# A causal-attention block on one core: the prologue's loads, weight splits, statistics and first attention tiles in another order

**Trace summary.** The page is one execution under the profiler, slowest core; times in us unless marked ns, Lnnn a source line. Parts: engine busy times, 40 slices in busy tenths (PEclk is TensorE's granted clock), DMA queues, the critical chain, the costliest instruction groups (busy, mean ns, idle before and its releaser), DMA issues.

```text
span 626.0 us, 22050 instructions
## 1 busy us (share of the span) xinstructions
PE 581.0 (93%) x7696; PEld 430.4 (69%) x7696; DVE 564.9 (90%) x1821; ACT 537.0 (86%) x1043; POOL 467.9 (75%) x532
## 2 busy tenths in 40 slices
PE   0558999999999999999999999999999999999874
PEld 0125677777777777777777777777777777777653
DVE  7787999899999999899999999899999999889932
ACT  2318999889998899889998899889998899889971
POOL 9004688877888788877887788877887788877983
PEclk9869999999999999999999999999999999999988
DMA  9432344434443344424443244424443344433200
GB/s 270 107 83 53 76 97 105 102 71 104 101 103 84 77 115 104 103 65 108 103 104 89 67 118 103 102 63 111 103 103 83 74 121 103 100 80 96 54 1 18
DMA packets 67598, 58.32 MB, mean 93 GB/s; under 512 B 8608, under 2 KB 67104, under 8 KB 67488
## 3 DMA queue, kind: packets, MB, share of 16 engines
q1 hardware_dynamic: 67488, 56.91, 38.0%
HBM read 4.32 MB, written 2.10 MB: 10 GB/s over the span
## 4 chain that ended last, share of the span: by engine, by line
PE 87%; DVE 7%; issue 2%; ACT 2%; POOL 2%; DMA 0%; POOLq 0%; DVEq 0%; ACTq 0%
PE job L750 29%; PE score L750 23%; PE y L750 17%; PE approx L750 11%; PE job L785 4%; DVE approx L657 1%; PE approx L825 1%; DVE stats L582 1%; POOL p_lo L421 1%; DVE xn L610 1%; DVE qk L627 1%; PE job L801 1%; ACT p L505 1%; DVE w_lo L604 0%; PE job L765 0%
## 5 line engine op out<-in xcount | busy, mean ns | idle before, releaser
L421 POOL TENSOR_TENSOR p_lo<-p,p_hi 128x512 f16<-128x512 f32 x256 | 298.8, 1174 | 125.2 <-ACT p_hi L512 123.6
L657 DVE CUSTOM_DVE_ANT_0 approx<-approx,maskb 128x512 f32<-128x512 f32 (+3 forms) x512 | 241.5, 506 | 14.2 <-PE approx L750 13.9
L505 ACT ACTIVATE p<-score 128x512 f32<-128x512 f32 x320 | 197.4, 617 | 35.5 <-PE score L750 34.1
L512 ACT ACTIVATE p_hi<-p 128x512 f16<-128x512 f32 x320 | 209.2, 654 | 2.0
L750 PE MATMUL score<-stack 128*128 128x128 f16 (+6 forms) x1408 | 209.8, 264 | 0.6 <-ACT p L505 0.6
L750 PE MATMUL y<-v_hi,p_hi 128*128 128x65 f16 x1280 | 149.0, 194 | 4.1 <-POOL p_lo L421 2.2
L750 PE MATMUL y<-v_lo,p_hi 128*128 128x64 f16 x1280 | 149.4, 193 | 0.0
L750 PE MATMUL y<-v_hi,p_lo 128*128 128x65 f16 x1280 | 149.3, 193 | 0.0
L750 PEld LDWEIGHTS y<-v_hi,p_hi 128*128 128x128 f16 x1280 | 120.9, 98 | 21.8 <-issue 5.2
L750 PE MATMUL approx<-stack 128*128 128x512 f16 (+3 forms) x512 | 122.9, 302 | 8.1 <-DMA stack<-qk 3.5
L750 PEld LDWEIGHTS y<-v_lo,p_hi 128*128 128x128 f16 x1280 | 118.5, 98 | 8.6
(11 more groups left out here) (84 smaller groups left out, 959.0 us busy)
## 6 DMA issues: line engine op xcount, KB each, us to landing
stack<-qk SPq DMA_DIRECT2D x384, 128.0 KB, 2.4
xs<-x_dram SPq DMA_DIRECT2D x8, 256.0 KB, 5.6
out_dram<-res SPq DMA_DIRECT2D x8, 256.0 KB, 2.6
stack<-mrow SPq DMA_DIRECT2D x64, 2.0 KB
w_raw<-wqT_dram SPq DMA_DIRECT2D x1, 512.0 KB, 4.7
w_raw<-wkT_dram SPq DMA_DIRECT2D x1, 512.0 KB, 5.9
w_raw<-wvT_dram SPq DMA_DIRECT2D x1, 512.0 KB, 6.9
w_raw<-wo_dram SPq DMA_DIRECT2D x1, 512.0 KB, 8.2
```

What stands on the lines that cost most here:

```text
L421: pool.tensor_tensor(p_lo[:, p % 2, s], p32[:, p % 2, s], p_hi[:, p % 2, s], ALU.subtract).then_inc(p_lo_pool, 1)
L505: nc.scalar.activation(p32[:, p % 2, c * 512:(c + 1) * 512], score_bank[(CH * p + c) % 2][:, :], ACT.Exp, scale=SCALE).then_inc(exp_done, 1)
L512: nc.scalar.activation(p_hi[:, p % 2, c * 512:(c + 1) * 512], p32[:, p % 2, c * 512:(c + 1) * 512], ACT.Copy).then_inc(p_hi_done, 1)
L657: last = V.tensor_tensor_reduce(src[:, at:at + w], src[:, at:at + w], maskb[:, T - w:T], 1.0, LOWEST, ALU.add, ALU.max, mx[:, b, h * TT + ...
```

**Starting point.**

| | kernel before |
|---|---|
| time, median of 3 runs | 627.85 us |
| the profiled execution: its time, its span | 627.75 us, 626.0 us |
| busy over the span: PE, VectorE, ScalarE, GpSimd | 581.0, 564.9, 537.0, 467.9 us |
| chain that ended last, share of the span: PE, VectorE | 87%, 7% |
| first matmul of the transposes of x; first of the projections | 11.76 us; 15.48 us |
| first matmul of the weighted values (y), in the body's first step | 57.45 us |
| 28 batch statistics in one piece, start and length | 21.93 us, 5.42 us |
| last step of `shift` (L598): 4 columns at 6.65 us; 28 columns later, GpSimd idle | 0.97 us; 0.18 us |
| three approximate passes on VectorE, start to end (first two) | 27.35 to 31.18, 35.93 to 39.64 us |
| low part of one q or k job on VectorE (L627) | 0.69 us |
| three f16 matmuls of a job, start of one to start of the next, at full clock | 0.22 us each |

**Reference program.**

```python
xn = _layernorm(x, axis=-1)                # x: 8 x 512 x 128, f32
q = jnp.einsum('ntc,hdc->nhtd', x, w_q)    # here x is xn; 16 heads of 64
k = jnp.einsum('ntc,hdc->nhtd', x, w_k)
v = jnp.einsum('ntc,hdc->nhtd', x, w_v)
a = jnp.einsum('nhtd,nhsd->nhts', q, k) * scale
a = jax.nn.softmax(jnp.where(causal, -jnp.inf, a), axis=3)
attn = jnp.einsum('nhts,nhsd->nthd', a, v).reshape(n, t, -1) @ w_o
s = jnp.einsum('btd,dm->btm', xn, Win) + bin_
h = jax.nn.relu(s[..., None] * W1 + b1)    # 64 units of 16
g = jnp.einsum('btmh,mh->btm', h, W2) + b2
out = x + attn + jnp.einsum('btm,md->btd', g, Wout) + bout
```

**Modification.** Five things are done. The fourteen small loads of the feed-forward weights move from SyncE's queue to GpSimd's, and the mask rows of the stack, which GpSimd wrote from 4.58 us on, are written after those loads and after the first two low parts of the weights; row D of the key mask gets its constant before the copies and not in one memset of the stack behind them. The high and low parts of w_q and w_k, and the low parts of w_v and w_o, are made in halves, each where it is first wanted; w_o's low part and that of `Win` move into the first batch's body. The `qk` buffer has three places for two, through the whole kernel. The statistics of batches 1 to 7 are spread over the prologue in batches, their variances and roots in two groups (batches 1 and 2 early, 3 to 7 at the prologue's end, the last inverses in slot 2 of the body). The jobs V2 and V3 move into the body of batch 0 (slots 0 and 1), and the first scores, exponentials and approximate passes are interleaved with the jobs.

```diff
+        if first and (slot, place) in ((0, 3), (1, 1)):
+            found.append(("V", 2 + slot))
...
-                ("V", 0), ("V", 1), ("V", 2), ("V", 3), ("Q", 4)]
-    APPROX_READ = [("K", 1), ("K", 2), ("V", 1)]
-    APPROX_MADE = [("K", 2), ("K", 3), ("V", 1)]
+                ("V", 0), ("V", 1), ("Q", 4)]
+    EARLY, LATER = (TT, 3 * TT), (3 * TT, NB * TT)
...
+        QB = 3
+        qk = sb("qk", [P, QB, 4, T], f16)
...
+        IDENTITY, WOUT_CLEAR, MX_CLEAR, STACKS_01, ALL_CONSTS = 12, 14, 16, 20, 16 + 2 * SB
...
+            sp.dma_start(w_raw[:, 0, :], wqT).then_inc(w_in[0], 16)
+            sp.dma_start(w_raw[:, 1, :], wkT).then_inc(w_in[1], 16)
+            load_x(1)
+            sp.dma_start(w_raw[:, 2, :], wvT).then_inc(w_in[2], 16)
+            load_x(2)
+            sp.dma_start(w_raw[:, 3, :].rearrange("p (g c) -> p g c", c=C), wo.rearrange("(g p) c -> p g c", p=P)).then_inc(w_in[3], 16)
+            for n in range(3, NB):
...
+                k_jobs = {which: (h + 1, k + 1) for kind, which, k, h, _ in numbered_prologue() if kind == "K"}
+                for p in range(2):
+                    stack_high(p, p, *k_jobs[p])
+                    stack_low(p, p, k_jobs[p][1])
+                stack_high(2, 2, *k_jobs[2])
+                sp.wait_ge(consts, STACKS_01)
+                sp.sem_inc(sp_on, 1)
+                maxima(0, 0)
+                stack_low(2, 2, k_jobs[2][1])
+                stack_high(3, 3, *k_jobs[3])
+                maxima(1, 1)
+                stack_low(3, 3, k_jobs[3][1])
...
+            pool.wait_ge(consts, 12)
+            pool.memset(mask_k[D:D + 1, :], MSC).then_inc(consts, 1)
+            pool.wait_ge(consts, 13)
+            def mask_rows(s):
                 for part, m in ((K_MX, mask_k), (Q_MX, mask_q)):
                     pool.tensor_copy(stack[D:P, s, part, :, :].rearrange("p h (j t) -> p (h j) t", t=P),
                                      m[D:P, :].unsqueeze(1).broadcast_to([P - D, 2 * TT, P])).then_inc(consts, 1)
-            pool.wait_ge(consts, 15 + 2 * SB)
-            pool.memset(stack[D:D + 1, :, K_MX, :, :], MSC).then_inc(consts, 1)
+            pool.dma_start(win_raw[:, :], w_in_dram).then_inc(w_in_ffn, 16)
+            pool.dma_start(bout[:, :], b_out.rearrange("(m o) -> m o", o=1)).then_inc(w_in_ffn, 16)
+            for half in range(2):
+                r = slice(half * M, (half + 1) * M)
+                pool.dma_start(wout_raw[r, :], w_out).then_inc(w_in_ffn, 16)
+                pool.dma_start(w1s[r, :], w1).then_inc(w_in_ffn, 16)
+                pool.dma_start(b1s[r, :], b1).then_inc(w_in_ffn, 16)
+                pool.dma_start(w2s[r, :], w2).then_inc(w_in_ffn, 16)
+                pool.dma_start(bin_[r, :], b_in.rearrange("(m o) -> m o", o=1)).then_inc(w_in_ffn, 16)
+                pool.dma_start(b2s[r, :], b2.rearrange("(m o) -> m o", o=1)).then_inc(w_in_ffn, 16)
+            pool.wait_ge(w_lo_done, 2)
+            pool.memset(wout[:, :, :], 0.0).then_inc(consts, 1)
+            pool.memset(mx[:, :, 2 * TT:P], 0.0).then_inc(consts, 1)
+            pool.memset(v_hi[:, :, :, :, D:VW], 1.0).then_inc(consts, 1)
+            pool.wait_ge(consts, 16)
+            for s in range(SB):
+                mask_rows(s)
+            pool.wait_ge(consts, ALL_CONSTS)
...
+                    if positive(g - QB + 1):
                         for h in range(2):
-                            act.wait_ge(st_in[(which - 2) % SB][h], 32 * uses(n, which - 2))
-                        act.wait_ge(mx_in[(which - 2) % SB], 32 * uses(n, which - 2))
-                    nc.scalar.activation(qk[:, which % 2, QH if kind == "Q" else KH, :], src[:, :], ACT.Copy,
+                            act.wait_ge(st_in[(which - QB) % SB][h], 32 * uses(n, which - QB))
+                        act.wait_ge(mx_in[(which - QB) % SB], 32 * uses(n, which - QB))
+                    nc.scalar.activation(qk[:, g % QB, QH if kind == "Q" else KH, :], src[:, :], ACT.Copy,
...
+                left, right, whole = slice(0, HD // 2), slice(HD // 2, HD), slice(0, HD)
+                root(0, TT, stat_done, 0)
+                weights_high(0, left)
+                weights_high(1, left)
                 for job in numbered_prologue():
                     high(0, *job)
-                    if job[:2] == ("K", 1):
-                        weights_high((2, 3), w_in_vo, 32)
-                        act.wait_ge(w_in_ffn, 16 * 14)
-                        nc.scalar.activation(win_hi[:, :], win_raw[:, :], ACT.Copy, scale=WS).then_inc(w_hi_done, 1)
-                        act.wait_ge(consts, 13)
-                        for half in range(2):
-                            r = slice(half * M, (half + 1) * M)
-                            nc.scalar.activation(wout[r, half, :], wout_raw[r, :], ACT.Copy, scale=WS).then_inc(w_hi_done, 1)
-                    if job[:2] == ("K", 3):
-                        root(TT, NB * TT, stat_steps(TT))
+                    if job[:2] == ("X", 0):
+                        weights_high(0, right)
+                        weights_high(1, right)
+                    if job[:2] == ("Q", 0):
+                        weights_high(2, whole)
+                    if job[:2] == ("K", 0):
+                        weights_high(3, whole)
+                    if job[:2] == ("K", 2):
+                        root(*EARLY, stat_done, stat_steps(TT))
+                    if job[:2] == ("Q", 3):
+                        exp(0, 0, 0)
+                        exp(0, 0, 1)
+                        p_high(0, 0, 0)
+                    if job[:2] == ("V", 0):
+                        exp(0, 0, 2)
+                        p_high(0, 0, 1)
+                        exp(0, 0, 3)
+                        p_high(0, 0, 2)
                     if job[:2] == ("V", 1):
-                        for c in range(2):
-                            exp(0, 0, c)
-                        p_high(0, 0, 0)
-                for c in range(2, CH):
-                    exp(0, 0, c)
-                    p_high(0, 0, c - 1)
-                p_high(0, 0, CH - 1)
+                        exp(0, 0, 4)
+                        p_high(0, 0, 3)
+                        p_high(0, 0, 4)
+                act.wait_ge(w_in_ffn, 16 * 14)
+                nc.scalar.activation(win_hi[:, :], win_raw[:, :], ACT.Copy, scale=WS).then_inc(w_hi_done, 1)
+                act.wait_ge(consts, WOUT_CLEAR)
+                for half in range(2):
+                    r = slice(half * M, (half + 1) * M)
+                    nc.scalar.activation(wout[r, half, :], wout_raw[r, :], ACT.Copy, scale=WS).then_inc(w_hi_done, 1)
+                root(*LATER, later_done, 0)
...
+            def weights_low(w, half):
+                s = slice(half * (HD // 2), (half + 1) * (HD // 2))
+                dve.wait_ge(w_hi_done, 1 + w + 2 * half if w < 2 else 3 + w)
+                V.scalar_tensor_tensor(w_lo[:, w, s], w_raw[:, w, s], WS, w_hi[:, w, s], ALU.mult, ALU.subtract).then_inc(w_lo_done, 1)
...
+                def batch_statistics(n, done):
+                    statistics(n * TT, (n + 1) * TT, done)
+                batch_statistics(0, stat_done)
+                variances(0, TT, stat_done, 0)
+                inverses(0, TT, stat_done, 0, 1)
                 normalise(0)
-                weights_low((0, 1))
+                weights_low(0, 0)
+                weights_low(1, 0)
                 for job in numbered_prologue():
+                    if job[:2] == ("K", 2):
+                        batch_statistics(2, stat_done)
+                    if job[:2] == ("Q", 4):
+                        p_low(0, 0, 0)
                     read(0, *job)
-                    if job[:2] == ("K", 1):
-                        statistics(*rest)
+                    if job[:2] == ("X", 0):
+                        weights_low(0, 1)
+                        batch_statistics(1, stat_done)
+                    if job[:2] == ("Q", 0):
+                        weights_low(1, 1)
+                    if job[:2] == ("K", 0):
+                        weights_low(2, 0)
+                    if job[:2] == ("Q", 1):
+                        weights_low(2, 1)
+                    if job[:2] == ("Q", 2):
+                        maxes(0, 0, 0)
+                        maxes(0, 0, 1)
                     if job[:2] == ("K", 2):
-                        weights_low((2, 3))
-                        dve.wait_ge(w_hi_done, 5)
-                        V.scalar_tensor_tensor(win_lo[:, :], win_raw[:, :], WS, win_hi[:, :], ALU.mult, ALU.subtract).then_inc(w_lo_done, 1)
-                    if job[:2] in APPROX_READ:
-                        p = APPROX_READ.index(job[:2])
-                        for c in range(CH):
-                            maxes(p, p, c)
-                        if p < 2:
-                            max_rows(0, p)
-                        if p == 1:
-                            variances(*rest, done)
+                        maxes(0, 0, 2)
+                        maxes(0, 0, 3)
```

(147 more changed lines are left out.)

19 lines of the change are left out of this document (5 added, 14 removed).

**After the run.** Faster: a run takes 0.59% less time than it did.

The kernel after takes 624.47 us (median of 4 runs, 623.87 to 625.28) against 628.13 us: a ratio of 0.9941, 95% interval 0.9929 to 0.9954. The profiled execution's span is 622.1 us. The gain is 3.7 us where 6.3 were forecast; the time lies in the range.

What follows compares the result with a forecast made beforehand. VectorE was taken to set the pace in the first 55 us, TensorE to be gapless in the body. A gain of 9 to 10 us less 3 to 4 given back was summed as -6.3: 621.5 us, range 616 to 626.

Steps and rivals of the forecast that it cites:

- The start: Before the first projection: with GpSimd's copies moved away and only halves of w_lo ahead, 5 to 6 us off, 15.48 to about 10.
- The body's start: Where the prologue ends and the body begins: near 45 to 46 us instead of 55, a gain of 9 to 10.
- the forecast's 30 to 31: VectorE's work from the first projection on, summed from the table: 30 to 31 us, ending near 41 if never idle.
- where 4 were allowed: Between first projection and body: stack DMA round trips and mask copies were to leave perhaps 4 us of VectorE waits.
- what is given back: Time lost again in the body through V2 and V3, low parts and two more table loads: together 3 to 4 us.
- thinner first slots: In the body's first slots: lighter work there was to absorb part of the moved work; no separate size given.
- The halves of the sum: Gain of 9 to 10 us at the body's start against 3 to 4 us given back, summed as -6.3 us.
- The low parts of `w_o` (output projection) and `Win` (feed-forward input) on VectorE: In the body: w_o's low part and others add some 2 us on VectorE, partly absorbed by the thinner first slots.
- The two extra table loads: ScalarE, at the body's start: the last root now follows exponentials, so two more table loads, one being 1.28 us.
- V2 and V3 in the body: In the body, where TensorE has no gap: these two jobs add 2.6 us of matmuls.

**Why the prediction was right in its direction and too large in its size.**

**The main cause of the gain is SyncE's queue.** In the new order of the prologue the copies of q and k into the stack are what everything waits for. With the fourteen small feed-forward loads put back on SyncE's queue and all else left as changed, the kernel took 628.04 us, ratio to the kernel before 0.9997: those issues (0.6 us each) held the queue until 21.2 us, the first stack copy was issued at 21.4 instead of 14.2 us, VectorE waited 7.3 instead of 2.8 us for the first approximate matmul, and the lead of 2.4 us over the kernel before at the end of batch 7's maxima became a lag of 1.7. The same move alone, in the old order, was worth nothing (628.46 us, ratio 1.0005; 0.4 us of lead), since VectorE was going through 28 statistics in that time. So in the time the rest of the change nets nothing by itself, and the queue nothing by itself; together they are worth 3.7 us. The whole change is not needed for most of it. In the kernel before, holding GpSimd's mask copies back and nothing else gave 626.01 us and a lead of 1.8 us; with the loads moved as well it took 624.24 us, at a lead of 2.1 us, so that most of this second step is not in the trace's lead. Which of the other edits (the halves of the weights, the spread statistics, the order of the jobs, the third buffer) make the new order profit from the free queue was not tested one by one. The change included the loads' move; the prediction gave it no price.

The Trainium skill, DMA: Bandwidth & Descriptors, section Issuing engines are not separate DMA queues, says that starting DMAs from several engines only saves the sequencer's time to initiate them, usually small beside the transfer. Here that time was fourteen issues, 9.0 us in all, in front of a copy on the path, and worth 3.6 us.

**The start.** The forecast took 5 to 6 us off before the first projection, to about 10 us, and carried them into the sum. They came (10.5 us) and in the new order were worth little (in the old order, holding the mask copies back alone gave 1.7 us): with GpSimd's mask copies put back beside VectorE's first work, the first projection slipped from 10.5 to 14.7 us and the time only from 624.47 to 625.21 us; at slot 5 the trace shows 1.4 us of the 4.2. The earlier start meets the loads of x and the weights: from 15 to 20 us the DMA share is 1.15, and the first stack copies, issued 7.6 us earlier than before (14.19 against 21.76 us), let the first approximate matmul start only 4.5 us earlier (20.79 against 25.24 us).

**The body's start** was put at 45 to 46 us "instead of 55", 9 to 10 us gained. The weighted values begin at 46.5 us for 57.45, and VectorE's first step of slot 0 at 47.0 for 57.1: 10.1 us of lead. The size is right by two errors that nearly cancel. The 55 stands in no row (the table has 57.45 us), and the new body starts 1 to 2 us later than forecast: from the first projection to slot 0, VectorE was busy 30.2 us, as the forecast's 30 to 31 had it, but idle 6.3 us (36.5 less 30.2) where 4 were allowed.

**The term that was mis-sized is what is given back**: 3 to 4 us in the forecast, 7.8 us measured (10.1 us of lead at slot 0, 2.3 at slot 5). The forecast's own items add up to 7.2 us (2.6 for V2 and V3, 2 for low parts, 2.6 for two table loads); it then put them together at 3 to 4, with thinner first slots as the only reason for such a discount and no row behind it, and it is this step that failed. (The halves of the sum, 9 to 10 gained and 3 to 4 given back, also make -6.0 at their middles and not the -6.3 stated.) Taken apart:

- The low parts of `w_o` (output projection) and `Win` (feed-forward input) on VectorE were put at 2 us, "partly absorbed by the thinner first slots". They cost 5 us. Without them the kernel took 619.04 us, 5.4 under the kernel after; the trace gives 2.5 us in slot 0, 1.15 in slot 3, 1.3 in slot 4. The first slots are thin for TensorE but not for VectorE, which is busy 39.6 of the 40 us from 60 to 100 us in the kernel after (TensorE 36.2; in the kernel before 39.1 and 38.7). The instruction for Win took 0.2 us in the old prologue and 1.18 in the body beside GpSimd, and TensorE waited 1.4 us for it:

```profile
50.92 1.18 DVE L645 SCALAR_TENSOR_TENSOR win_lo<-win_raw,win_hi 128x64 f16<-128x64 f32 x1
...
52.24 0.31 PE L825 MATMUL job<-xT_hi,win_hi 128*64 128x256 f16 x2 [1.43 <-DVE win_lo L645]
```

Those for w_o push p_lo (the low part of the exponentials) behind the start of a p_lo of GpSimd, and VectorE's then took 1.25 us for 0.69. What the rest of slot 0's 2.5 us is was not isolated.
- The two extra table loads are 2.6 us long (1.28 each), and the forecast counted them as given back; with a Copy for the late Sqrt slot 0 was 1.3 us shorter and the median 1.5 us lower. Half of them hides. The Trainium skill, ScalarE: Activation LUTs, section What ACT_TABLE_LOAD costs, gives about 1283 ns for the load and 1380 ns more for a drain; the trace agrees on the first (1.28 us) and shows no second part: the exponential starts at 47.44 us, right behind the load that ends at 47.43.
- V2 and V3 in the body were priced at 2.6 us of TensorE. With both back in the prologue the body started 3.4 us later and its first slots took 1.9 us less, and the kernel took 626.05 us: they cost 1.9 us where they went and saved 3.4 us where they came from, a net gain of 1.5 us. The forecast had the cost near enough; in its sum the saving is inside the earlier start of the body.

The three pieces, 5.0, 1.3 and 1.9 us by the traces, make 8.2 us against the 7.8 given back.

**The tail.** 1.5 of the 3.9 us between the two profiled spans are no work of the prologue. The same stretch of both, counted from the last `mrow`, first the kernel before (us, busy by engine from TensorE on, TensorE's clock, DMA share, GB/s):

```profile
595.00:600.00 5.00, 2.83 (x53) 2.30 (x52) 1.72 (x5) 4.52 (x10) 4.82 (x6) 0.98 0.00 0
600.00:605.00 5.00, 5.00 (x46) 2.55 (x45) 2.31 (x2) 1.89 (x4) 4.63 (x7) 0.68 0.01 3
```

and the kernel after:

```profile
592.60:597.60 5.00, 2.83 (x54) 2.24 (x53) 1.72 (x5) 4.52 (x10) 4.82 (x6) 1.00 0.00 0
597.60:602.60 5.00, 5.00 (x74) 3.74 (x73) 2.31 (x2) 3.42 (x7) 4.63 (x7) 1.00 0.02 3
```

The same output projection of nine matmuls ran from 600.18 to 603.81 us at mostly the lower clock level (1.2 GHz) before, 3.6 us, and from 597.58 to 599.68 us at the full one after, 2.1 us; in the window ahead of it TensorE had been busy 2.83 of 5 us in both. Of the ten traces, six show this projection slowed (tails of 33.5 to 34.1 us) and four at full clock (32.5 to 33.4 us). The kernel with the loads back on SyncE's queue, which had lost the gain, is among the four; the shorter tail is thus no sign of the change working. Why the clock falls in one and not in the other is open, and nothing shows how often it does in the executions without a trace. Of the medians' 3.7 us the trace gives 2.4 as lead; what the remaining 1.3 us are in the untraced executions is not shown.

**What to carry to other kernels.**

When work in a prologue is reordered so that a copy becomes the first thing others wait for, look at what stands ahead of it in its issuing queue: small loads can cost their issue time (0.43 to 0.83 us each here, for 0.2 to 32 KB), and the same move is worth nothing while the waiting engine still has other work. A body that one engine limits in its steady state may be limited by another in its first slots; price moved work by the busy share of the engine that takes it, in that stretch, look at what it then runs beside, and allow no discount that no row supports. Compare milestones of the two traces, not only spans: a lead of 10 us at the body's start said nothing of the end.

**What the hardware showed that was not expected.**

- A VectorE instruction on 128 x 64 elements (low part of Win) took 0.2 us in the old prologue and 1.18 us in the body beside GpSimd's work; xn on 128 x 128 took 0.34 us on average in the new prologue and 1.06 in the old one, beside GpSimd's copies. The batch statistics took 0.28 to 0.29 us beside GpSimd's work, as without it.
- Which of two overlapping instructions is lengthened went by which began first. GpSimd's copies before started every 0.98 us, and VectorE's four xn took 3.97 us, one per copy. VectorE's p_lo at 81.52 us, behind one of GpSimd that ran from 81.06 to 82.22 us, ended at 82.77 us; at 78.32 us, ahead of GpSimd's at 78.46 us, it took its usual 0.69 us and GpSimd's 1.57 us for 1.16.
- Fourteen loads of at most 32 KB, issued on SyncE, held its queue for 9 us (12.2 to 21.2 us).
- The stack copies issued before 20 us in the kernel after, amid the large loads, took a median of 4.3 us to landing; those of the kernel before, issued from 21.76 us on, took 2.4 us.
- The same job near the end took 2.1 or 3.6 us by TensorE's clock, with the same busy time ahead of it.
